# Sorting and the lists of packed rows two tiles ahead in a mean-embedding projection

## Chip, cores and metric

The kernel runs on one core of a Trainium2 chip. The metric is the device time of one execution in microseconds (us); lower is better. Profiles come from separate, profiled executions of the same program.

## What is computed

1024 users have 200 item ids each. An id below 12500 is valid. The rows of the embedding table (12500 x 512, float32) of the valid ids are averaged per user, and the averages are multiplied by a weight matrix (512 x 12500) and get a bias.

```python
valid = sequence_ids < emb_table.shape[0]              # sequence_ids: 1024 x 200, drawn up to 109962
safe_ids = jnp.where(valid, sequence_ids, 0)
seq_emb = emb_table[safe_ids] * valid[..., None].astype(emb_table.dtype)
denom = jnp.maximum(valid.sum(axis=1, keepdims=True).astype(seq_emb.dtype), 1.0)
user_repr = seq_emb.sum(axis=1) / denom                # 1024 x 512
logits = user_repr @ proj_w + proj_b                   # 1024 x 12500
```

About one id in nine is valid, so a user has some 23 valid ids.

## The kernel before, in words

*Tiles.* The users form 8 tiles of 128, one user per partition. For each tile VectorE sorts its ids (`sort`): four operations make keys in which a valid id is positive, and five rounds each take the eight largest keys (MAX8), turn them into row numbers, and strike them out. That gives up to 40 valid ids per user.

*Columns.* The first 26 sorted ids of a tile are its columns. GpSimd gathers one column (128 rows of 2 KB) per indirect DMA into a ring of 12 row buffers (`rows`). VectorE adds a column, masked, into `sums` (`add_column`); all columns of tile 0, the last eight of tile 1 and the last two of tile 2 are added by TensorE instead, by a product with a diagonal matrix (`sum_column`). A pair of ring buffers is used again when the columns in it have been added (`wait_used`).

*Packed rows.* The few valid ids beyond column 26 are packed, over the users of a tile, into one list of at most 128 rows. `choose` (VectorE) marks which list slots belong to which user, `list_rest` (TensorE) transposes the marks and moves values and places into a PSUM bank, `fill_slots` (VectorE) turns them into row numbers, `place` (ScalarE) copies the transposed marks to SBUF. GpSimd gathers the list (`rest_rows`) after column 13 of the tile, and `sum_rest` (TensorE) adds the rows to their users; `rest_share` (ScalarE) scales the result. Ids beyond 40 per user or 128 per list go through a branch that is not taken here.

*Mean.* `mean_of` (VectorE) makes a tile's mean, `turn` (TensorE) transposes it, `mean_high` and `mean_low` split it into a high and a low part.

*Units.* The weights come in blocks of 500 columns, loaded by SP, split by ScalarE (`w_high`) and VectorE (`w_low`); five split blocks are kept. A unit is one block times one tile: 12 matmuls (high x high, high x low, low x high, four each) into one of six PSUM banks. There are 200 units. `units` is the order: tile 0 starts alone with block 0, and tile t joins when the first `JOIN[t]` blocks have been used, at unit `joined[t]` = 0, 10, 22, 35, 51, 65, 81, 98. A unit's result is moved out by ScalarE (units below 65, `EARLY`, whose bias TensorE adds by one more matmul) or by VectorE (later ones, with the bias), and stored by SP.

*Order.* Every engine runs a fixed list. For each unit r, the loops of ScalarE, VectorE and TensorE write out what is due: splitting of blocks at `split_due`, columns at `column_due`, the last steps of a mean two or three units ahead of its join. Sort rounds of tile t+1 stand behind columns 1, 5, 9, 13 and 17 of tile t, the choosing for tile t+1 behind column 19 (column 15 of tile 1); tiles 1 and 2 are sorted before the loop. The list of tile t+1 is made at the join of tile t:

```python
if r in joined[:-1]:
    list_rest(t + 1)                        # TensorE, behind unit r
if r and r in joined[:-1]:
    fill_slots(joined.index(r) + 1)         # VectorE, at unit r
if r in joined[:-1]:
    place(joined.index(r) + 1)              # ScalarE, at unit r
```

On GpSimd a gather of packed rows stands behind column 13 and waits for its list: `pool.wait_ge(s_rest_index, t + 1)`. Engines learn of each other's progress by counting semaphores alone.

## Time and profile before

| | |
|---|---|
| time, median of 3 runs | 701.46 us (691.85 to 702.25) |
| profiled execution: span from its first to its last instruction (no other time of it is noted) | 706.5 us |
| TensorE matmuls busy | 638.1 us, 90% of the span |
| VectorE busy | 392.3 us, 56% |
| ScalarE busy | 152.0 us, 22% |
| GpSimd busy | 231.4 us, 33% |
| DMA | 155.73 MB, 220 GB/s over the span |
| mean granted TensorE clock | 0.951 of full |
| chain that ended last | TensorE 82%, "issue" 7%, unknown queue 4%, VectorE, DMA and ScalarE 2% each |

In the profile PE is TensorE's matmuls, PEld its weight loads, DVE VectorE, ACT ScalarE, POOL GpSimd, SP SyncE. L784 is line 784 of the kernel: the matmuls of the units. A busy PE is not PE at its peak, since matmuls overlap and their ends are modelled. "issue" is a wait that the profile can't explain, "remote" one that it puts down to something outside the core's own instructions; in both an engine may wait for a semaphore whose setting is recorded nowhere else.

### The profile page before, as it was taken

What the parts mean: (1) busy time and instruction counts of PE and PEld (TensorE: products, weight loads), DVE (VectorE), ACT (ScalarE), POOL (GpSimd) and SP (SyncE); (2) the same over time, 40 slices, a digit from 0 to 9 for tenths busy, and PEclk for the clock granted to TensorE, in tenths of its full rate; (3) what the DMA queues carried; (4) which work ended last, traced back from release to release, by engine and by line L of the source; (5) the groups of instructions that cost most, each with busy time, mean ns of one, the idle gap of its engine ahead of it and who ended that gap; (6) DMA issues with size and microseconds to landing.
All of it is one profiled execution on the core that took longest, in us unless ns stands there. A gap on an engine that the chain in (4) does not pass through costs nothing.

```text
span 706.5 us, 7460 instructions
## 1 busy us (share of the span) xinstructions
PE 638.1 (90%) x2629; PEld 490.3 (69%) x2629; DVE 392.3 (56%) x695; ACT 152.0 (22%) x181; POOL 231.4 (33%) x227
## 2 busy tenths in 40 slices
PE   1968596978979969959999999999999999999998
PEld 1326365756747747737887878888888888888886
DVE  7487954966936636924976864533333333434442
ACT  7504523415113314103102003210011111112110
POOL 6676573773743462751655500000000000000000
PEclk9979798999979989969999999999999999999999
DMA  9767994984966964964967925955545555566743
GB/s 317 261 244 257 386 370 133 342 273 134 315 202 181 310 188 149 363 196 135 326 208 238 322 102 184 304 169 158 162 158 174 160 174 178 165 216 197 210 148 109
DMA packets 75110, 155.73 MB, mean 220 GB/s; under 512 B 7975, under 2 KB 62450, under 8 KB 75066
## 3 DMA queue, kind: packets, MB, share of 16 engines
q1 hardware_dynamic: 57786, 107.73, 45.6%
q0 software_dynamic: 17280, 47.47, 21.2%
q8 instruction: 21, 0.34, 0.2%
q14 instruction: 23, 0.19, 0.1%
HBM read 113.14 MB, written 51.20 MB: 233 GB/s over the span
## 4 chain that ended last, share of the span: by engine, by line
PE 82%; issue 7%; another core or an unknown queue 4%; DVE 2%; DMA 2%; ACT 2%; POOL 0%; DVEq 0%; POOLq 0%; ACTq 0%
PE acc L784 74%; PE turned L740 4%; PE acc L789 2%; DMA rows<-in_L_rec_emb_table_dram,index 2%; PE turned L732 1%; ACT stage L397 1%; ACT w_hi L406 1%; PE turned L715 0%; POOL rows L339 0%; ACT rest_mean L423 0%; DMA ids_sb<-in_r_sequence_ids_dram 0%; DVE top L483 0%; DVE count L604 0%; DVE key L487 0%
## 5 line engine op out<-in xcount | busy, mean ns | idle before, releaser
L339 POOL DMA_INDIRECT rows<-in_L_rec_emb_table_dram,index x208 | 221.8, 1066 | 122.2 <-issue 64.8
L784 PE MATMUL acc<-w_hi,mean_hi 128*128 128x500 f32 x800 | 234.9, 415 | 19.2 <-issue 14.2
L784 PE MATMUL acc<-w_lo,mean_hi 128*128 128x500 f32 x800 | 220.7, 397 | 4.5 <-issue 4.5
L784 PE MATMUL acc<-w_hi,mean_lo 128*128 128x500 f32 x800 | 218.8, 395 | 3.3 <-issue 3.3
L784 PEld LDWEIGHTS acc<-w_hi,mean_hi 128*128 128x128 f32 x800 | 153.7, 193 | 54.7 <-issue 22.4
L592 DVE TENSOR_TENSOR stage<-acc,bias_sb 128x500 f32<-128x500 f32 x135 | 91.1, 677 | 180.3 <-PE acc L784 173.5
L784 PEld LDWEIGHTS acc<-w_lo,mean_hi 128*128 128x128 f32 x800 | 154.0, 193 | 39.4 <-issue 7.4
L784 PEld LDWEIGHTS acc<-w_hi,mean_lo 128*128 128x128 f32 x800 | 153.9, 192 | 36.2 <-issue 4.4
L530 DVE SCALAR_TENSOR_TENSOR sums<-rows,mask,sums 128x512 f32<-128x512 f32 x165 | 124.2, 752 | 9.4
L406 ACT ACTIVATE w_hi<-w_raw 128x2000 fp32r<-128x2000 f32 x39 | 72.9, 1875 | 230.6 <-PE acc L784 210.3
L397 ACT ACTIVATE stage<-acc 128x500 f32<-128x500 f32 x65 | 37.5, 587 | 140.3 <-remote 62.6
L578 DVE TENSOR_TENSOR w_lo<-w_raw,w_hi 128x1000 fp32r<-128x1000 f32 x39 | 46.6, 1194 | 14.2 <-ACT w_hi L406 14.2
L580 DVE TENSOR_TENSOR w_lo<-w_raw,w_hi 128x1000 fp32r<-128x1000 f32 x39 | 46.6, 1194 | 0.0
L567 DVE SCALAR_TENSOR_TENSOR mean<-sums,inv_count,rest_mean 128x512 f32<-128x512 f32 x8 | 6.0, 751 | 54.9 <-ACT rest_mean L423 45.1
L789 PE MATMUL acc<-bias_sb,pick 89*128 89x500 bf16 x65 | 26.0, 400 | 1.8 <-issue 1.8
L339 POOL DMA_INDIRECT rest_rows<-in_L_rec_emb_table_dram,rest_index x8 | 8.1, 1008 | 50.1 <-DVE sums L530 47.4
L423 ACT ACTIVATE rest_mean<-turned,inv_count 128x512 f32<-128x512 f32 x8 | 5.5, 688 | 87.4 <-PE turned L732 59.0
L740 PE MATMUL turned<-rows,diags_at_lo 128*128 128x512 f32 x22 | 15.0, 800 | 6.2 <-DMA rows<-in_L_rec_emb_table_dram,index 5.5
L483 DVE MAX8 top<-key 128x8 f32<-128x200 f32 x40 | 14.6, 366 | 8.9 <-issue 5.0
L789 PEld LDWEIGHTS acc<-bias_sb,pick 89*128 89x128 bf16 x65 | 6.9, 106 | 18.2 <-issue 18.2
L740 PE MATMUL turned<-rows,diag 128*128 128x512 f32 x20 | 11.1, 694 | 7.7 <-DMA rows<-in_L_rec_emb_table_dram,index 7.7
L740 PEld LDWEIGHTS turned<-rows,diags_at_lo 128*128 128x128 f32 x22 | 4.5, 235 | 15.7 <-DMA rows<-in_L_rec_emb_table_dram,index 13.5
(101 smaller groups left out, 195.2 us busy)
## 6 DMA issues: line engine op xcount, KB each, us to landing
w_raw<-in_L_rec_proj_w_dram SPq DMA_DIRECT2D x39, 1000.0 KB
out_dram<-stage SPq DMA_DIRECT2D x72, 500.0 KB
out_dram<-stage SPq DMA_DIRECT2D x56, 250.0 KB
bias_sb<-in_L_rec_proj_b_dram SPq DMA_DIRECT2D x29, 250.0 KB
raw_at_hi<-in_L_rec_proj_w_dram SPq DMA_DIRECT2D x4, 1000.0 KB
raw_at_lo<-in_L_rec_proj_w_dram SPq DMA_DIRECT2D x4, 1000.0 KB
rows<-in_L_rec_emb_table_dram,index POOLq DMA_INDIRECT x208
ids_sb<-in_r_sequence_ids_dram SPq DMA_DIRECT2D x1, 700.0 KB, 4.3
```

Of the source, the lines that this page charges most:

```text
L339: return pool.indirect_dma_start(out=dst, out_offset=None, in_=table, in_offset=bass.IndirectOffsetOnAxis(ap=column, axis=0), bounds_check ...
L397: nc.scalar.activation(stage[:, g % STAGE, r - stores[g][0]], acc[:, r % BANKS, 0:BW], ACT.Copy).then_inc(s_moved_early, 1)
L406: nc.scalar.activation(w_hi[:, q % SPLIT], raw(q), ACT.Copy).then_inc(s_w_hi, 1)
L483: dve.max(eight, key[:]).then_inc(s_sort, 1)
L530: dve.scalar_tensor_tensor(sums[:], rows[:, c % ROWS], mask[:, t, j:j + 1], sums[:], ALU.mult, ALU.add).then_inc(s_summed, 1)
L578: dve.tensor_tensor(w_lo[:, q % SPLIT, 0:half], raw(q)[:, 0:half], w_hi[:, q % SPLIT, 0:half].bitcast(F32), ALU.subtract)
L580: dve.tensor_tensor(w_lo[:, q % SPLIT, half:], raw(q)[:, half:], w_hi[:, q % SPLIT, half:].bitcast(F32), ALU.subtract).then_inc(s_w_lo, 1)
L592: dve.tensor_tensor(stage[:, g % STAGE, r - stores[g][0]], acc[:, r % BANKS, 0:BW], bias_sb[:, i % BIAS], ALU.add).then_inc(s_moved, 1)
L732: nc.tensor.matmul(turned[:], placed[:, t % PLACED], rest_rows[:], start=t > 0, stop=t >= len(ON_PE)).then_inc(s_rest, 1)
L740: nc.tensor.matmul(turned[:], diagonal_of(c), rows[:, c % ROWS], start=j == 0, stop=j == FAST - 1).then_inc(s_added, 1)
L784: last = nc.tensor.matmul(bank, first, second, start=part + k == 0, stop=part == 2 and k == K - 1 and r >= EARLY)
L789: last = nc.tensor.matmul(bank, pick[:, q % NB:q % NB + 1].to_broadcast([BIAS_ROWS, P]), bias_parts, start=False, stop=True)
```

## The change

Sorting and choosing move from one tile ahead to two: `sort_ahead` puts the rounds of tile t+2 behind columns 0, 3, 6, 9 and 12 of tile t and the choosing for tile t+2 behind column 15, from tile 1 on. The list of tile t is made two units after the join of tile t-2 (`listed` = 2, 12, 24, 37, 53, 67 for tiles 2 to 7), not at the join of tile t-1; the list of tile 1 is made between the columns of tile 0, in a PSUM bank of its own (`second_list`). `sum_rest` waits for the next tile's list to have been copied out, since the list lies in the bank that it writes. Ahead of the loop VectorE splits blocks 0 and 1 before it sorts tile 1, blocks 2 and 3 before it sorts tile 2, and ScalarE makes the high part of block 1 before most of tile 0's diagonals.

```diff
--- before.py
+++ after.py
@@ -38,7 +38,7 @@
     MORE = -(-(SEQ - FAST) // TOP)
     KEY_OPS = 4
     SORT_OPS = KEY_OPS + 2 * ROUNDS
-    SORT_NEXT, SELECT_NEXT = (1, 5, 9, 13, 17), 19
+    SORT_NEXT, SELECT_NEXT, LIST_AFTER = (0, 3, 6, 9, 12), 15, 2
     TURN_AHEAD, MEAN_AHEAD, REST_AHEAD, SUM_AHEAD = 1, 3, 3, 3
     RAW_AT, PARTS_AT = 2, 3
     VALUES, PLACE, TOTALS, BEFORE = P, P + REST, 2 * P, 2 * P + 2 * TILES
@@ -75,6 +75,8 @@
     late_first = [min(r for r, (x, _) in enumerate(units) if x == q and r >= EARLY) for q in late]
     late_last = [max(r for r, (x, _) in enumerate(units) if x == q) for q in late]
 
+
+    listed = [None, None] + [joined[t - 2] + LIST_AFTER for t in range(2, TILES)]
 
     pe_columns = [range(*ON_PE[t]) if t < len(ON_PE) else range(0) for t in range(TILES)]
     by_pe = [j in pe_columns[t] for t in range(TILES) for j in range(FAST)]
@@ -188,7 +190,7 @@
         sums = ctx.enter_context(nc.psum_tensor("sums", [P, HID], F32))
         overs = sums[0:1]
 
-        first_list = acc[:, BANKS - 1]
+        first_list, second_list = acc[:, BANKS - 1], acc[:, BANKS - 2]
 
         s_ids0 = sem("first_ids_loaded")
         s_ids = sem("ids_loaded")
@@ -268,7 +270,7 @@
             return first_diags[c] if c < FAST else diag[:, nth[c] % DIAGS]
 
         def list_of(t):
-            return turned if t else first_list
+            return (first_list, second_list)[t] if t < 2 else turned
 
         @block.sync
         def _(sp):
@@ -431,20 +433,21 @@
             act.wait_ge(s_masks, 2)
             for c in pe_columns[0][0:8]:
                 diagonal(c)
+            w_high(1)
             act.wait_ge(s_bias_raw, 16 * len(PART_AT))
             nc.scalar.activation(bias_parts, bias_raw, ACT.Copy).then_inc(s_bias_hi, 1)
             for c in pe_columns[0][8:]:
                 diagonal(c)
             place(0)
-            w_high(1)
             w_high(2)
             w_high(3)
+            place(1)
             rest_share(0)
             mean_high(0)
             w_high(4)
             for r in range(UNITS):
-                if r in joined[:-1]:
-                    place(joined.index(r) + 1)
+                if r - 1 in listed:
+                    place(listed.index(r - 1))
                 if r + TURN_AHEAD in joined[1:]:
                     mean_high(joined.index(r + TURN_AHEAD))
                 for t in range(1, TILES):
@@ -539,6 +542,13 @@
                 dve.scalar_tensor_tensor(select[:], slots[:], before[:, t:t + 1], select[:], ALU.is_ge,
                                          ALU.mult).then_inc(s_select, 1)
 
+            def sort_ahead(c):
+                t, j = divmod(c, FAST)
+                if t + 2 < TILES and j in SORT_NEXT:
+                    sort(t + 2, SORT_NEXT.index(j))
+                if t + 2 < TILES and j == SELECT_NEXT:
+                    choose(t + 2)
+
             def fill_slots(t):
 
                 dve.wait_ge(s_listed, t + 1)
@@ -654,8 +664,13 @@
             dve.wait_ge(s_count, 16)
             dve.tensor_copy(need[:], rounds_f[:]).then_inc(s_need, 1)
             dve.wait_ge(s_need, 1)
+            w_low(0)
+            w_low(1)
             for r in range(ROUNDS):
                 sort(1, r)
+            choose(1)
+            w_low(2)
+            w_low(3)
             dve.wait_ge(s_bias_hi, 1)
             dve.tensor_tensor(bias_parts[low], bias_raw[low], bias_parts[low], ALU.subtract)
             dve.tensor_tensor(bias_raw[lowest], bias_raw[lowest], bias_parts[lowest], ALU.subtract).then_inc(s_bias_parts, 1)
@@ -664,25 +679,22 @@
             dve.wait_ge(s_bias_parts, 2)
             dve.tensor_tensor(bias_parts[lowest], bias_raw[lowest], bias_parts[lowest], ALU.subtract).then_inc(
                 s_bias_parts, 1)
-            w_low(0)
-            choose(1)
-            w_low(1)
-            sum_further(0)
-            w_low(2)
             for r in range(ROUNDS):
                 sort(2, r)
+            sum_further(0)
+            fill_slots(1)
+            choose(2)
             mean_of(0)
-            w_low(3)
             mean_low(0)
+            w_low(4)
             for c in range(FAST, FAST + 4):
                 add_column(c)
-            fill_slots(1)
-            w_low(4)
+                sort_ahead(c)
             for r in range(UNITS):
                 if r >= EARLY:
                     move_out(r)
-                if r and r in joined[:-1]:
-                    fill_slots(joined.index(r) + 1)
+                if r - 1 in listed:
+                    fill_slots(listed.index(r - 1))
                 for q in range(SPLIT, LOADS):
                     if split_due[q] == r:
                         w_low(q)
@@ -692,11 +704,7 @@
                 for c in range(FAST, COLS):
                     if not by_pe[c] and column_due(c) == r and c >= FAST + 4:
                         add_column(c)
-                        t, j = divmod(c, FAST)
-                        if 1 < t and t + 1 < TILES and j in SORT_NEXT:
-                            sort(t + 1, SORT_NEXT.index(j))
-                        if t + 1 < TILES and j == (SELECT_NEXT if t > 1 else 15):
-                            choose(t + 1)
+                        sort_ahead(c)
                 for t in range(1, TILES):
                     if r + MEAN_AHEAD == joined[t]:
                         sum_further(t)
@@ -718,8 +726,8 @@
             def list_rest(t):
 
                 pe.wait_ge(s_select, 2 * t + 2)
-                if t:
-                    pe.wait_ge(s_mean_lo, t)
+                if t > 1:
+                    pe.wait_ge(s_mean_lo, t - 1)
                 place_in = list_of(t)
                 nc.tensor.transpose(place_in[:, 0:P], select[:], ident[:])
                 nc.tensor.matmul(place_in[:, VALUES:VALUES + REST], select[:], top[:, t, FAST:SORTED], start=True, stop=True)
@@ -727,7 +735,7 @@
                                  start=True, stop=True).then_inc(s_listed, 1)
 
             def sum_rest(t):
-                pe.wait_ge(s_placed, t + 1)
+                pe.wait_ge(s_placed, min(t + 2, TILES) if t else 1)
                 pe.wait_ge(s_rest_rows, 16 * (t + 1))
                 nc.tensor.matmul(turned[:], placed[:, t % PLACED], rest_rows[:], start=t > 0,
                                  stop=t >= len(ON_PE)).then_inc(s_rest, 1)
@@ -751,6 +759,8 @@
             pe.wait_ge(s_count, 14)
             list_rest(0)
             for c in pe_columns[0]:
+                if c == FAST - 3 * CH:
+                    list_rest(1)
                 if c == FAST - CH:
                     sum_rest(0)
                 sum_column(c)
@@ -771,6 +781,8 @@
                     pe.wait_ge(s_w_lo, q + 1)
                 if r >= BANKS:
                     wait_moved(pe, r - BANKS + 1)
+                if r == BANKS - 2:
+                    pe.wait_ge(s_placed, 2)
                 bank = acc[:, r % BANKS, 0:BW]
                 if r == joined[t]:
                     pe.wait_ge(s_mean_hi, t + 1)
@@ -783,8 +795,8 @@
                         first, second = ((hi, high), (hi, low), (lo, high))[part]
                         last = nc.tensor.matmul(bank, first, second, start=part + k == 0,
                                                 stop=part == 2 and k == K - 1 and r >= EARLY)
-                if r in joined[:-1]:
-                    list_rest(t + 1)
+                if r in listed:
+                    list_rest(listed.index(r))
                 if r < EARLY:
                     last = nc.tensor.matmul(bank, pick[:, q % NB:q % NB + 1].to_broadcast([BIAS_ROWS, P]), bias_parts,
                                             start=False, stop=True)
```

## Rows read from the trace of the kernel before

**Rows 1.** Page, part 2: granted TensorE clock in tenths, 40 slices of the span.
```profile
PEclk9979798999979989969999999999999999999999
```

**Rows 2.** Waits of PE: line, what ended them, total us, times, longest.
```profile
PE acc L784 <- issue: 22.0, 16, 5.9
PE turned L740 <- DMA rows<-in_L_rec_emb_table_dram,index: 13.2, 4, 7.7
```

**Rows 3.** Waits of POOL, same columns.
```profile
POOL rows L339 <- DVE sums L530: 49.3, 20, 12.0
POOL rest_rows L339 <- DVE sums L530: 47.4, 6, 10.2
```

**Rows 4.** Timeline of POOL, tile 2: start, us, engine, line, operation, [idle before <-releaser].
```profile
109.85 1.00 POOL L339 DMA_INDIRECT rows<-in_L_rec_emb_table_dram,index  x1 [0.31 <-issue]
120.53 1.00 POOL L339 DMA_INDIRECT rest_rows<-in_L_rec_emb_table_dram,rest_index  x1 [9.69 <-DVE sums L530]
...
127.21 1.94 POOL L339 DMA_INDIRECT rows<-in_L_rec_emb_table_dram,index  x1 [0.30 <-issue]
```

**Rows 5.** Timeline of PE around joins 1 and 2.
```profile
103.47 0.60 PE L715 MATMUL turned<-ident,mean 128*128 128x128 f32 x4
...
105.72 1.07 PE L784 MATMUL acc<-w_hi,mean_lo 128*128 128x500 f32 x4
...
112.91 2.00 PE L784 MATMUL acc<-w_hi,mean_hi 128*128 128x500 f32 x4 [5.89 <-issue]
...
162.28 1.76 PE L784 MATMUL acc<-w_hi,mean_hi 128*128 128x500 f32 x4 [4.70 <-ACT mean_hi L412]
```

**Rows 6.** Timeline of ACT at join 1 and ahead of join 4.
```profile
112.17 0.60 ACT L412 ACTIVATE mean_hi<-turned 128x512 fp32r<-128x512 f32 x1 [5.01 <-remote]
...
259.37 0.59 ACT L397 ACTIVATE stage<-acc 128x500 f32<-128x500 f32 x1 [14.62 <-remote]
```

**Rows 7.** Timeline of POOL, ends of two runs, start of one.
```profile
157.81 1.00 POOL L339 DMA_INDIRECT rows<-in_L_rec_emb_table_dram,index  x1 [0.30 <-issue]
...
237.90 1.00 POOL L339 DMA_INDIRECT rows<-in_L_rec_emb_table_dram,index  x1 [6.41 <-DVE sums L530]
...
260.07 1.00 POOL L339 DMA_INDIRECT rows<-in_L_rec_emb_table_dram,index  x1 [0.30 <-issue]
```

**Rows 8.** Timeline of DVE, from the sort of tile 1 to mean 1.
```profile
19.18 0.26 DVE L469 TENSOR_SCALAR shift<-ids_sb 128x200 f32<-128x200 int32 x1
...
36.05 0.67 DVE L660 TENSOR_TENSOR bias_sb<-bias_sb 25x500 bf16<-25x500 f32 x1 [1.64 <-remote]
...
38.58 1.23 DVE L578 TENSOR_TENSOR w_lo<-w_raw,w_hi 128x1000 fp32r<-128x1000 f32 x1
...
40.84 0.27 DVE L537 TENSOR_SCALAR select<-slots,through 128x128 f32<-128x128 f32 x1
...
47.71 0.26 DVE L469 TENSOR_SCALAR shift<-ids_sb 128x200 f32<-128x200 int32 x1
...
53.97 0.75 DVE L567 SCALAR_TENSOR_TENSOR mean<-sums,inv_count,rest_mean 128x512 f32<-128x512 f32 x1
...
65.13 0.22 DVE L545 TENSOR_SCALAR rank<-turned,own_slot 128x1 f32<-128x1 f32 x1 [4.36 <-remote]
...
101.53 0.75 DVE L567 SCALAR_TENSOR_TENSOR mean<-sums,inv_count,rest_mean 128x512 f32<-128x512 f32 x1 [7.43 <-issue]
```

**Rows 9.** Timeline of POOL, column 20 of tile 0, column 18 of tile 1.
```profile
36.91 1.36 POOL L339 DMA_INDIRECT rows<-in_L_rec_emb_table_dram,index  x1 [3.03 <-PE turned L740]
...
78.45 1.00 POOL L339 DMA_INDIRECT rows<-in_L_rec_emb_table_dram,index  x1 [0.30 <-issue]
```

**Rows 10.** Timeline of SP's queue: weight loads.
```profile
40.95 3.17 SPq L278 DMA_DIRECT2D w_raw<-in_L_rec_proj_w_dram  x2
```

**Rows 11.** Busy time of 20 to 40 us: engines, PEclk, DMA share, GB/s.
```profile
20.00:40.00 20.00, 16.34 (x36) 5.93 (x34) 8.76 (x28) 6.89 (x9) 12.93 (x14) 0.99 0.59 195
```

**Rows 12.** Timeline of DVE ahead of join 7.
```profile
418.42 0.68 DVE L592 TENSOR_TENSOR stage<-acc,bias_sb 128x500 f32<-128x500 f32 x1 [2.16 <-PE acc L784]
```

## The prediction, made before the changed kernel ran

> **What bounds the kernel now.** I read the page first, in its slices of 17.7 us: TensorE's granted clock is below full in six of the first eighteen and in none after them [rows 1]. So TensorE has pauses in the first 320 us alone, and a change in the sorting and gathering can act only on what it loses there. The view of waits by engine names that loss: 22.0 us of matmuls that wait for "issue", and 13.2 us of column sums that wait for gathered rows, 7.7 us of it in one piece [rows 2]. It is the start of the pipeline, and then one stall around each join (the unit where a new tile's mean is first used).
>
> Next I asked what GpSimd waits for, since it issues all gathers. Two groups stand out: 47.4 us in six waits before the gather of the packed rows (tiles 2 to 7), and 49.3 us in twenty waits before ordinary gathers; both end by column sums of VectorE [rows 3]. The first is what the change attacks: after column 13 of tile 2, GpSimd stands still for 9.69 us, because the list of that tile is made only at its join [rows 4].
>
> Third, what happens at a join. The transposes of tile 1's mean are recorded on TensorE at 103.47 [rows 5], but ScalarE, which copies them, starts at 112.17 [rows 6], and TensorE's first unit of the new tile at 112.91, after 5.89 us idle [rows 5]. GpSimd had issued fourteen gathers one after the other until 110.85 [rows 4]; what TensorE had finished was seen 1.3 us after that run ended. At tile 4 the same: a run of 18 gathers from 237.90 to 261.07, each 1.3 us after the one before [rows 7], and in it ScalarE waits 14.62 us for a unit's end, until 259.37 [rows 6]. So in this trace TensorE's counts reach the other engines late whenever gathers follow each other without a break, and a **break in the gathers** is what frees the join. GpSimd's idle time is then not all loss, and to remove a wait of GpSimd can cost at a join.
>
> **The change part by part.** Durations are from the profiled execution, span 706.5 us.
>
> *Start (tile 0).* Before, VectorE begins to sort tile 1 at 19.18 and gets to the bias at 36.05; the same five rounds for tile 2 take 6.26 us (47.71 to 53.97) [rows 8]. So about 16.87 - 6.26 = 10.6 us of it are waits. The change puts the subtractions of weight blocks 0 and 1 there, each about 2.3 us (two halves of 1.2 us), which wait for nothing but ScalarE. Ahead of the first mean stand newly one more block (2.3), the filling of list 1 (four operations of 0.2) and the choosing of tile 2 (two of about 0.3) [rows 8], 3.7 us in all. If all waits stay, the mean of tile 0 comes 3.7 us later than 53.97; if they go, VectorE is early and the gathers decide. Those lose 3.03 us before column 20, where GpSimd waits for TensorE's count [rows 9], and they then meet two weight loads of 1 MB each on SP's queue, which blocks 0 and 1 release from 40.95 on [rows 10]. The change sends these two out after 21, into a stretch where the DMA engines are busy 0.59 of the time [rows 11]; but the loads that blocks 2 and 3 release then come near 40, so I credit no relief. I take -3.0 (the wait of column 20), bounds -6 (twice that, if the last gathers land early too) and +3.7.
>
> Here the Trainium skill speaks against the change. What the trace shows: most gathers last 1.00 us, and the one at 127.21, beside a block's subtraction, 1.94 us [rows 4]; a block thus costs GpSimd about 0.9 us, hidden behind TensorE's own column sums at that time. The Trainium skill's page "SBUF — State Buffer", section "Who interferes with whom", says that a VectorE instruction with two inputs in SBUF and a GpSimd instruction that reads SBUF shut each other out for a whole instruction. By it the two blocks would hold the gathers of tile 0 for all of their time.
>
> *Tile 1.* All of a sort (6.3 us) now lies between the columns of tile 1. VectorE had 7.43 us idle ahead of mean 1 [rows 8], which covers it. Newly ScalarE waits at unit 3 for the filling of list 2, which stands behind the subtraction of block 6 and the columns 4 to 7 on VectorE; behind ScalarE's wait are the high part of block 7 and the moving out of unit 3, and behind these TensorE, which needs block 7 four units later. I cost it at nothing; without that slack it is one block, 2.3 us. The packed rows of tile 1 no longer wait, but column 18, for which TensorE waited 7.7 us, was issued at 78.45 [rows 9] after column 7 had been added, since the ring holds 12 rows; that add still stands behind block 6, and now behind one more sort round. I take 0, bounds -5 and +4.
>
> *Join 1.* The packed rows of tile 2 are issued without a wait, so the run can go on past column 13; against that, VectorE now starts a sort between columns 0 and 1 of the next tile (about 2.3 us: keys and one round), and column 12 must wait for column 1. One makes the run longer by 1.3 to 2.6 us, the other breaks it. I take half of the stall of 5.89, -3.0; bounds -8 (with the half-speed unit behind it) and +2.6.
>
> *Join 2.* The run ends at 158.81 with column 13 of tile 3 [rows 7], and TensorE's stall of 4.70 us ends at 162.28 [rows 5]. With the sort ahead of column 1, columns 12 and 13 (2.6 us) fall out of this run: -2.6, bounds -4.7 and +1.3.
>
> *Join 3.* Columns 14 to 17 of tile 3 come earlier by its wait for the list, one of the six [rows 3], but column 18 has to wait for column 7, which is behind block 15 as before. What is left is about one gather's spacing (1.3 us, [rows 7]): -1.3, bounds -3 and 0.
>
> *Joins 4 to 7.* The gather at 237.90 waits 6.41 us for column 9 of tile 4 [rows 7], which stands behind block 20 before and after. The run of 18 that follows is neither shorter nor earlier, so the stall stays: 0, bounds -5 and +2.6 for both together. From tile 6 on VectorE moves out each unit: the one that it starts on at 418.42 had to be waited for, 2.16 us [rows 12], and the last column and mean of tile 7 stand right behind it. It keeps step with TensorE, so earlier rows gain nothing: 0.
>
> List 1 and list 2 on TensorE (three small matmuls each, under 1 us) move ahead of column 20 and behind unit 2: 0, as the first stands where column 20 is awaited anyhow. The sum of packed rows waits newly for the next tile's list to be copied out; that is due 3 to 10 units earlier: 0; a copy that came too late would cost TensorE up to a unit, 2.9 us.
>
> **Sum:** -3.0 + 0 - 3.0 - 2.6 - 1.3 = -9.9 us, 706.5 to 696.6. The runs' median is 701.46, 0.7% under that span; scaled, 701.46 x 696.6 / 706.5 = 691.6 us.
>
> **The rivals.**
> *A, the wait changes its name.* The waits for lists go, and GpSimd waits for the ring of 12 rows instead, whose slots VectorE frees at the same times. For: the second group of waits is as large as the first already [rows 3], and all my terms but the first hang on this. Time: 701 (697 to 706).
> *B, longer runs, slower.* If GpSimd, no longer stopped at column 14, carries on with packed rows and two columns at joins 1 to 5, TensorE's counts come 3 gathers of 1.3 us later at each: 5 x 3.9 = 19.5 us at most, half of it where the ring stops the run: 711 to 721. It decides if columns 14 and 15 follow column 13 without a break. Against: the sort put ahead of column 1.
> *C, the shared port.* By a full hold, blocks 0 and 1 keep the gathers of tile 0 back by 4.6 rather than 1.8 us: the start's -3.0 becomes about 0, time 694.6. The gather at 127.21 [rows 4], lengthened by 0.9 us beside a block of 2.3, speaks for a part of it only. A full hold is what the Trainium skill's "SBUF — State Buffer", "Who interferes with whom", would make of it.
> *D, the joins come free.* With breaks at joins 1 to 3 the stalls go wholly: 5.89 + 4.70 [rows 5], for join 3 a third of the other 16.1 us of issue waits [rows 2], 5.4, and the unit behind each at half the granted clock, in which four matmuls take 2.00 and not 1.07 us [rows 5], 3 x 3 x 0.93 = 8.4. That is 24.4 us: 677.
>
> **How the numbers follow.** Forecast (684 to 697, likeliest 691.6) 0.42, A 0.25, B 0.13, C 0.06, D 0.14. Two per cent, about what a measurement of this kernel can tell, is 14 us: faster needs under 687.4, which holds D and a good third of the forecast, 0.31; slower needs over 715.5, half of B and the chance that several terms end at their upper bounds, 0.10; the rest, 0.59, is no change. The range takes in the forecast, A and C, the near edge of B (711) short of 2 us and D (677) short of 1: 678 to 709, which leaves B and half of D out.
>
> **What would show it.** Right: no wait of GpSimd before packed rows from tile 1 on, the first unit near 53, weight loads 4 and 5 issued near 22, stalls at joins 1 and 2 shorter, those at joins 4 and 5 as before, and waits for column sums larger than 49.3 us. Wrong: VectorE's sort of tile 1 still ending near 36 with two blocks put ahead of it (the first unit then near 59); runs of gathers over 18 long; or TensorE held at unit 5 to 7 by a block whose subtraction is late.

## The result, and the profile after

The changed kernel takes 711.77 us (median of 4 runs, 710.63 to 713.10), the kernel before 701.66 in the same comparison: a ratio of 1.019, 95% interval 1.0153 to 1.0226. Ratios, here and below, go by the runs in the faster of a kernel's two states alone, and so are not the quotients of the medians. The changed kernel is slower by 1.5 to 2.3%, where the prediction had 691.6 us and a range up to 709. Its profiled execution has a span of 709.9 us. That of before (706.5) is longer than every other execution of its kernel noted here (up to 704.2): the two spans lie 3.4 us apart, the medians 10.1, so that some 7 us of what the stages below gain on it are no gain on a usual execution.

The granted clock of the changed kernel (page, part 2, 40 slices of 17.7 us), which answers to [rows 1]; below 9 in eight of the first nineteen slices and in none after:

```profile
PEclk9996989898796998998999999999999999999999
```

Waits of PE and of POOL in the changed kernel (line, what ended them, total us, times, longest), which answer to [rows 2, 3]. L796 is what was L784, L748 what was L740, L341 what was L339; L723 transposes a mean:

```profile
PE acc L796 <- issue: 20.9, 22, 2.4
PE turned L748 <- DMA rows<-in_L_rec_emb_table_dram,index: 11.6, 9, 4.2
PE turned L723 <- issue: 9.9, 2, 9.1
...
POOL rows L341 <- DVE sums L533: 93.6, 29, 10.0
...
POOL rest_rows L341 <- issue: 2.4, 8, 0.3
```

The change does what it says: GpSimd's 47.4 us ahead of the packed rows [rows 3] are gone, 2.4 us in eight waits are left. And nearly all of them are back in the other group, which went from 49.3 to 93.6 us: GpSimd now waits for the ring. TensorE's pauses put to "issue" are as large as before, and a new one of 9.1 us stands ahead of the first mean.

Three stretches of the changed kernel's timeline (start, us, engine, line, operation, idle before and releaser). First the start, which answers to [rows 8 to 10]:

```profile
19.13 1.20 DVE L588 TENSOR_TENSOR w_lo<-w_raw,w_hi 128x1000 fp32r<-128x1000 f32 x1
...
21.47 2.59 SPq L280 DMA_DIRECT2D w_raw<-in_L_rec_proj_w_dram  x2
...
36.38 0.99 POOL L341 DMA_INDIRECT rows<-in_L_rec_emb_table_dram,index  x1 [0.31 <-issue]
...
58.60 1.00 POOL L341 DMA_INDIRECT rows<-in_L_rec_emb_table_dram,index  x1 [0.31 <-issue]
69.11 1.00 POOL L341 DMA_INDIRECT rows<-in_L_rec_emb_table_dram,index  x1 [9.51 <-DVE sums L533]
...
46.98 1.88 PE L748 MATMUL turned<-rows,diags_at_lo 128*128 128x512 f32 x4
57.99 1.11 PE L723 MATMUL turned<-ident,mean 128*128 128x128 f32 x4 [9.13 <-issue]
60.73 2.00 PE L796 MATMUL acc<-w_hi,mean_hi 128*128 128x500 f32 x4 [1.63 <-issue]
...
56.46 0.69 ACT L425 ACTIVATE rest_mean<-turned,inv_count 128x512 f32<-128x512 f32 x1 [9.32 <-remote]
```

VectorE is early (blocks 0 and 1 from 19.13 on), the two loads go out at 21.47, and column 20 no longer waits (0.31 in place of 3.03 us). But so GpSimd issues 39 gathers from 5.8 to 59.6 without a gap, most of them 1.3 us apart. TensorE's column sums are recorded as done at 48.86; ScalarE reads their result only at 56.46, and the first unit starts at 60.73.

Second, join 2 and what follows it. Columns 0 to 17 and the packed rows of tile 3 go out in one run from 152.29 to 176.81 (its last gather stands here; columns 24 and 25 of tile 2 go ahead of them without a break, from 149.48), where before a run ended at 158.81 [rows 7]:

```profile
162.60 1.25 PE L796 MATMUL acc<-w_hi,mean_hi 128*128 128x500 f32 x4
...
171.61 0.39 PE L796 MATMUL acc<-w_hi,mean_hi 128*128 128x500 f32 x1 [1.74 <-issue]
172.31 0.38 PE L796 MATMUL acc<-w_hi,mean_hi 128*128 128x500 f32 x1 [0.31 <-issue]
173.73 0.76 PE L796 MATMUL acc<-w_hi,mean_hi 128*128 128x500 f32 x1 [1.04 <-issue]
175.14 0.58 PE L796 MATMUL acc<-w_hi,mean_hi 128*128 128x500 f32 x1 [0.64 <-issue]
...
182.55 2.22 PE L796 MATMUL acc<-w_hi,mean_hi 128*128 128x500 f32 x4
...
175.81 1.00 POOL L341 DMA_INDIRECT rows<-in_L_rec_emb_table_dram,index  x1 [0.30 <-issue]
185.82 1.97 POOL L341 DMA_INDIRECT rows<-in_L_rec_emb_table_dram,index  x1 [9.01 <-DVE sums L533]
```

Join 2 itself is fine (162.60, no wait), but towards the end of the run TensorE goes on by single matmuls with pauses between them: unit 24 takes 10.94 us, from 171.61 to 182.55, in place of 2.96 before. Third, join 3, which lies in a run of 19 gathers from 197.01 to 221.61 (shown from column 0 of tile 4 on):

```profile
202.37 1.00 POOL L341 DMA_INDIRECT rows<-in_L_rec_emb_table_dram,index  x1 [0.46 <-issue]
...
220.61 1.00 POOL L341 DMA_INDIRECT rest_rows<-in_L_rec_emb_table_dram,rest_index  x1 [0.30 <-issue]
...
211.85 0.60 PE L723 MATMUL turned<-ident,mean 128*128 128x128 f32 x4
...
225.20 2.00 PE L796 MATMUL acc<-w_hi,mean_hi 128*128 128x500 f32 x4 [3.56 <-ACT mean_hi L414]
...
221.15 0.59 ACT L399 ACTIVATE stage<-acc 128x500 f32<-128x500 f32 x1 [12.96 <-remote]
...
224.46 0.59 ACT L414 ACTIVATE mean_hi<-turned 128x512 fp32r<-128x512 f32 x1
```

The mean's transposes are recorded at 211.85 and read at 224.46. Two things thus happen in a run: TensorE itself pauses, and what it has finished is taken up late. In the trace's semaphore events three of TensorE's counts of units come at 176.53, 179.44 and 179.57, 6.7 to 9.7 us behind the records of its matmuls and the last two 0.13 us apart; of the 451, 134 and 72 recorded counts of VectorE, ScalarE and GpSimd none is over 0.02 us late.

A late count also keeps back the gathers that come next. ScalarE waits 14.97 us for the count of 176.53 and only then makes the high part of a block; VectorE waits 12.46 us for that part, and column 7 of tile 3, for whose slot column 18 waits, is added behind it:

```profile
176.56 0.59 ACT L399 ACTIVATE stage<-acc 128x500 f32<-128x500 f32 x1 [14.97 <-remote]
...
180.00 1.86 ACT L408 ACTIVATE w_hi<-raw_at_lo 128x2000 fp32r<-128x2000 f32 x1
181.97 1.20 DVE L588 TENSOR_TENSOR w_lo<-raw_at_lo,w_hi 128x1000 fp32r<-128x1000 f32 x1 [12.46 <-ACT w_hi L408]
```

In the kernel before, column 18 of tile 3 and column 0 of tile 4 went out 10 and 14 us earlier:

```profile
175.72 1.94 POOL L339 DMA_INDIRECT rows<-in_L_rec_emb_table_dram,index  x1 [0.30 <-issue]
...
188.00 1.00 POOL L339 DMA_INDIRECT rows<-in_L_rec_emb_table_dram,index  x1 [0.31 <-issue]
```

The stages by the start of the first unit of each tile (PE's timeline; us from the one before). The third column belongs to an experiment below:

| stage | before | changed | two gaps |
|---|---|---|---|
| to the first unit | 56.2 | 60.7 | 58.2 |
| join 1 | 56.7 | 54.1 | 51.8 |
| join 2 | 49.4 | 47.8 | 45.4 |
| join 3 | 51.6 | 62.6 | 41.5 |
| join 4 | 59.5 | 58.0 | 49.8 |
| join 5 | 55.6 | 50.4 | 46.9 |
| joins 6 and 7 | 96.3 | 94.9 | 95.2 |

### The profile page after: what moved, and what is told of

It reads as the page before. It is cut to its first block, busy times and chain, and to the rows that moved or that the text cites. A ratio compares the mean times of both kernels' runs of the same rounds, so it can differ in the third digit from the quotient of the medians.

```text
span 709.9 us, 7463 instructions
## 1 busy us (share of the span) xinstructions
PE 642.3 (90%) x2629; PEld 490.6 (69%) x2629; DVE 393.4 (55%) x695; ACT 152.3 (21%) x181; POOL 227.6 (32%) x227
## 3 DMA queue, kind: packets, MB, share of 16 engines
q0 software_dynamic: 17280, 47.47, 22.0%
## 4 chain that ended last, share of the span: by engine, by line
PE 82%; issue 7%; DVE 4%; DMA 3%; another core or an unknown queue 3%; ACT 1%; DVEq 0%; ACTq 0%
PE acc L796 75%; PE turned L748 4%; DMA rows<-in_L_rec_emb_table_dram,index 3%; PE acc L801 2%; DVE sums L533 1%; PE turned L740 1%; PE turned L723 1%; ACT w_hi L408 1%; ACT stage L399 0%; DVE w_lo L590 0%; DVE key L490 0%; DVE top L486 0%; DMA ids_sb<-in_r_sequence_ids_dram 0%; DVE count L614 0%
## 5 line engine op out<-in xcount | busy, mean ns | idle before, releaser
L341 POOL DMA_INDIRECT rows<-in_L_rec_emb_table_dram,index x208 | 217.9, 1048 | 175.2 <-DVE sums L533 93.6
L796 PE MATMUL acc<-w_hi,mean_hi 128*128 128x500 f32 x800 | 238.0, 419 | 11.7 <-issue 8.0
L796 PE MATMUL acc<-w_hi,mean_lo 128*128 128x500 f32 x800 | 220.9, 397 | 9.6 <-issue 9.3
L796 PE MATMUL acc<-w_lo,mean_hi 128*128 128x500 f32 x800 | 220.8, 397 | 3.8 <-issue 3.6
L796 PEld LDWEIGHTS acc<-w_hi,mean_hi 128*128 128x128 f32 x800 | 155.3, 196 | 48.3 <-issue 16.0
L796 PEld LDWEIGHTS acc<-w_hi,mean_lo 128*128 128x128 f32 x800 | 153.8, 192 | 43.6 <-issue 11.9
L796 PEld LDWEIGHTS acc<-w_lo,mean_hi 128*128 128x128 f32 x800 | 154.2, 193 | 39.8 <-issue 7.7
L748 PE MATMUL turned<-rows,diags_at_hi 128*128 128x512 f32 x30 | 15.8, 665 | 3.2 <-DMA rows<-in_L_rec_emb_table_dram,index 3.2
L748 PE MATMUL turned<-rows,diag 128*128 128x512 f32 x20 | 12.3, 740 | 6.6 <-DMA rows<-in_L_rec_emb_table_dram,index 6.6
L588 DVE TENSOR_TENSOR w_lo<-raw_at_lo,w_hi 128x1000 fp32r<-128x1000 f32 x4 | 4.8, 1197 | 24.1 <-ACT w_hi L408 24.1
L582 DVE TENSOR_TENSOR mean_lo<-turned,mean_hi 128x512 fp32r<-128x512 f32 x8 | 5.5, 688 | 19.8 <-ACT mean_hi L414 14.8
L723 PE MATMUL turned<-ident,mean 128*128 128x128 f32 x32 | 5.5, 298 | 11.2 <-issue 9.9
```

Of the source, the lines that this page charges most:

```text
L341: return pool.indirect_dma_start(out=dst, out_offset=None, in_=table, in_offset=bass.IndirectOffsetOnAxis(ap=column, axis=0), bounds_check ...
L588: dve.tensor_tensor(w_lo[:, q % SPLIT, 0:half], raw(q)[:, 0:half], w_hi[:, q % SPLIT, 0:half].bitcast(F32), ALU.subtract)
L723: last = nc.tensor.transpose(turned[:, k * P:(k + 1) * P], mean[:, k * P:(k + 1) * P], ident[:])
L748: nc.tensor.matmul(turned[:], diagonal_of(c), rows[:, c % ROWS], start=j == 0, stop=j == FAST - 1).then_inc(s_added, 1)
L796: last = nc.tensor.matmul(bank, first, second, start=part + k == 0, stop=part == 2 and k == K - 1 and r >= EARLY)
```

## The experiments

**Theory L**: what the changed kernel lost is the gap that the old wait put into the gathers; in long runs of gathers TensorE pauses and its counts come late. **Rivals**: the wait for a unit of TensorE ordered something else; the new order of the start is at fault; the ring, the pace of the gathers or the bytes that they move are what counts. Each ratio is to the kernel before, run beside it on the same chip (medians 698.8 to 704.0), with its 95% interval. In the expectations the time of a unit is counted up to its start, from the start of the one before.

**Parts undone.** The old wait alone (e3), the old order of the start alone (e4), both (e8):

```diff
                         pool.wait_ge(s_rest_index, t + 1)
+                        if t:
+                            pool.wait_ge(s_product, joined[t - 1] + 1)
```

In e4, ScalarE's high part of block 1 goes back behind the diagonals of tile 0, VectorE's subtractions of blocks 0 to 2 behind the sort of tile 1 and that of block 3 behind the first mean, as before.

> The changed kernel, but the gather of packed rows of tile t waits again for the unit at which tile t-1 joins, so that GpSimd stops behind column 13 as it did before; lists and sorts stay two tiles ahead. Theory L: the break at the joins comes back, units 13, 24, 25 and 35 lose their pauses, the late start (4.5 us) stays; 698 to 706. Rival R: a wait more can't help; 711 to 716.

Measured: 698.57 us, ratio 0.9963 (0.9931 to 0.9995). One wait gives the whole loss back, and GpSimd's 6.9 us ahead of tile 3's packed rows return with it. TensorE's pauses put to "issue" don't go:

```profile
172.14 1.00 POOL L341 DMA_INDIRECT rest_rows<-in_L_rec_emb_table_dram,rest_index  x1 [6.92 <-DVE sums L535]
```

```profile
PE acc L798 <- issue: 21.3, 12, 8.4
```

What comes back lies where the wait stands: units 23 to 25 take 9.3 us in place of 21.4 (8.8 before), units 11 to 13 9.3 in place of 15.9 (8.9), and the first unit is as late as in the changed kernel (61.48).

> The changed kernel with the order of VectorE and ScalarE before the loop as it was: blocks 0 to 2 are split behind the sort of tile 1, block 3 behind mean 0; sorts and lists stay ahead. Theory L: the break at column 20 of tile 0 comes back and the first unit starts at about 56 and not 60.7, the later joins stay long; 705 to 709. Rival R: most of the loss was made at the start by VectorE's moved work, and it comes back; 700 to 703.

Measured: 709.86 us, 1.0144 (1.0117 to 1.0170). Column 20 waits 3.07 us again and the first unit is at 58.21 instead of 60.73: by the medians the start is 2 of the 10 us, but the interval overlaps that of the changed kernel.

> The changed kernel with both the old wait ahead of the packed gather and the old order of the start; sorting, lists and the lists' banks stay as changed. The two alone gave 698.6 and 709.9 beside 711.8. If they add up: 696 to 698 us, faster than before by 0.4 per cent. If the old start lengthens the runs of the first tiles as it did alone: 698 to 701.

Measured: 696.45 us, 0.9959 (0.9925 to 0.9993): by the medians the two add up, though the ratio can't be told from that of e3, and what else the change moves is worth some 0.4%, between 0.1 and 0.75.

**Is it the gap, and how long must it be?** First a gap after every sixth gather, by a wait until that gather has landed, in the changed kernel (e2) and in that of before (e5):

```diff
                     gather(rows[:, c % ROWS], index[:, t, j:j + 1]).then_inc(s_rows[c % ROWS], 16)
+                    if c % 6 == 5:
+                        pool.wait_ge(s_rows[c % ROWS], 16 * (c // ROWS + 1))
```

> The changed kernel, with one thing added: after every sixth gather GpSimd waits until that gather has landed, so that no run of gathers is longer than six (before: up to 20 between waits). Theory L (long runs: TensorE's counts are seen late while gathers follow each other without a break): the late counts at the start, in units 11 to 13, 24 and 25, 35 and 48 go, some 25 to 40 us of TensorE's pauses; 675 to 695 us against 711.8. Rival R (the ring and VectorE's moved work set the pace, the length of runs doesn't matter): 35 waits of some 2 us each only slow the gathers; 712 to 725.

> The kernel before, with GpSimd waiting for every sixth gather to land. Theory L: its own stalls at joins 1 to 5 (some 33 us, and the slow clock behind them) go for the most part; 665 to 690. Rival R: the gathers get slower and nothing else changes; 702 to 715.

Measured: 749.62 us, 1.0696 (1.0659 to 1.0733), and 743.36, 1.0626 (1.0606 to 1.0645). Both far off what theory L expected. Waits of POOL and PE in e2:

```profile
POOL rows L341 <- DMA rows<-in_L_rec_emb_table_dram,index: 80.3, 16, 7.8
...
PE turned L725 <- DVE mean L579: 49.0, 6, 13.5
PE turned L750 <- DMA rows<-in_L_rec_emb_table_dram,index: 39.7, 8, 15.2
```

TensorE's units wait nowhere for "issue" now, so the gaps do what the theory says of them; but GpSimd pays 80.3 us at 16 of the 34 places, its gathers fall behind, and column sums and means wait for rows. The next ones put the gap at one place only, ahead of the packed rows: a wait for the gather issued three before (e6), four short fills of [128, 64] in a chain (e7), and twenty of them (e10, ahead of the wait for the list); the edit of e7:

```diff
+                        for k in range(4 if t >= 1 else 0):
+                            if k or t > 1:
+                                pool.wait_ge(s_idle, 4 * (t - 1) + k)
+                            pool.memset(idle[:], 0.0).then_inc(s_idle, 1)
+                        if t >= 1:
+                            pool.wait_ge(s_idle, 4 * (t - 1 + 1))
                         alone()
                         gather(rest_rows[:], rest_index[:, t:t + 1]).then_inc(s_rest_rows, 16)
```

> The changed kernel, where GpSimd, ahead of the gather of packed rows of tiles 1 to 7, waits until the gather issued three before it has landed: a break of some 1 to 5 us at one place of each tile, which has nothing to do with a unit of TensorE. If the breaks in the runs of gathers are what the changed kernel lost (theory L), about all of the loss comes back, as with the old wait: 697 to 704 us. If the old wait helped because it waited for a unit of TensorE, or because the packed rows came later in the order of things (rival), this gives 709 to 714.

> The changed kernel with four short fills of 64 numbers per partition on GpSimd, each waiting for the one before, ahead of the gather of packed rows of tiles 1 to 7: a break of about 1 us that waits for nothing but GpSimd. Theory L with any gap in the issues being enough: 697 to 704 us. If a gap must be long, as the waits of 4.6 to 6.9 us with the old wait were, or if it is the wait for TensorE that counts: 707 to 713.

> The run with four short fills, with twenty in place of four and nothing else: by the 1.67 us that four took with what lies around them and 0.20 us for each, GpSimd issues no gather for some 4.9 us ahead of the packed one of tiles 1 to 7. If the runs need a long gap (theory L with a length: 0.9 to 1.2 us of idle time let no late count through, 2.9 us and more did): 697 to 703 us, the counts of units 12, 13, 24 and 25 in time. If only a wait for a unit of TensorE helps, at any length: 708 to 713.

Measured: 712.49 (1.0205, 1.0146 to 1.0264), 708.10 (1.0113, 1.0075 to 1.0152) and 698.47 us (0.9994, 0.9968 to 1.0020). The gap of tile 2 in e6, and in e10, on POOL's timeline:

```profile
118.84 0.99 POOL L341 DMA_INDIRECT rest_rows<-in_L_rec_emb_table_dram,rest_index  x1 [1.01 <-issue]
```

```profile
117.72 4.13 POOL L357 MEMSET idle<- 128x64 f32 x20
122.75 1.00 POOL L343 DMA_INDIRECT rest_rows<-in_L_rec_emb_table_dram,rest_index  x1 [0.90 <-POOL idle L357]
```

A gap of 1.0 us in a run does nothing, one of 1.7 a little, one of 5.0, which waits for nothing but GpSimd itself, all that the old wait did (units 23 to 25 take 9.3 us here too). The rival by which a unit of TensorE had to be awaited falls.

**Two gaps a tile.** Runs of 18 to 21 also cross from tile to tile, so a second gap goes ahead of column 4 of tiles 2 to 7: with the old start (e11, fourteen fills; e16, seven), on the kernel before, which has its own wait at the packed rows (e12), with the old wait and the old start (e13), with the new start and a gap ahead of column 20 of tile 0 (e14), and with three more in tiles 0 and 1 and the old start (e17); the edit of e11 without the old start:

```diff
+            gaps = [(t, j) for t in range(2, TILES) for j in (4, REST_AT)]
             for t in range(TILES):
                 for j in range(FAST):
                     c = FAST * t + j
+                    if (t, j) in gaps:
+                        at = 14 * gaps.index((t, j))
+                        for k in range(14):
+                            if at + k:
+                                pool.wait_ge(s_idle, at + k)
+                            pool.memset(idle[:], 0.0).then_inc(s_idle, 1)
+                        pool.wait_ge(s_idle, at + 14)
```

> The changed kernel with the old order of the start and two gaps of some 3.7 us (fourteen fills) in each of tiles 2 to 7, ahead of the gather of column 4 and of the packed one. Theory L: the runs of 18 to 20 gathers become runs of 8 to 10, units 35, 48, 63 and 64, which took 12.6, 11.0, 8.4 and 5.3 us with the old wait and the old start, come to 4 to 6 each: 683 to 693 us, faster than both kernels. If the gaps cost TensorE its rows: 700 to 720.

> The kernel before with a gap of some 3.7 us ahead of the gather of column 4 of tiles 2 to 7; its wait ahead of the packed gather stays. Theory L: it too loses time to late counts, at units 34 (11.3 us), 49 (10.1), 61 and 62 (9.6, 9.3), and gains 6 to 14 of it: 686 to 694 us. If only the changed kernel suffers from the runs: 699 to 704.

> The changed kernel with the old wait and the old start, and a gap of some 3.7 us ahead of the gather of column 4 of tiles 2 to 7. Beside the run without the gap (696.5) theory L gives 682 to 691 us: units 35 and 48 lose their 12.6 and 11.0 us for 4 to 6. If these two long units have another cause: 695 to 700.

Measured: 671.33 us (0.9624, 0.9588 to 0.9661), 678.31 (0.9704, 0.9652 to 0.9756) and 676.24 (0.9664, 0.9613 to 0.9716). All three beat the lower end of what theory L expected, and e11 beats both kernels, the one before by 27 us. Join 3 in e11:

```profile
191.83 2.87 POOL L357 MEMSET idle<- 128x64 f32 x14
195.61 1.00 POOL L343 DMA_INDIRECT rows<-in_L_rec_emb_table_dram,index  x1 [0.90 <-DVE sums L540]
...
193.65 0.66 PE L733 MATMUL turned<-ident,mean 128*128 128x128 f32 x4 [1.24 <-DVE mean L587]
...
196.91 1.25 PE L806 MATMUL acc<-w_hi,mean_hi 128*128 128x500 f32 x4
...
194.50 0.61 ACT L424 ACTIVATE mean_hi<-turned 128x512 fp32r<-128x512 f32 x1
```

From the transposes to ScalarE's copy 0.85 us, where it was 12.6; the unit after it runs its first four matmuls in 1.25 us, not 2.00: the granted clock is 1.00 from 155.4 to 197.0, in the changed kernel 0.82 from 163 to 226. GpSimd spends 12 times 3.8 us on gaps and waits 18.0 us in place of 93.6 for column sums of VectorE: the gaps lie for the most part where it would have waited anyhow.

> The run with two gaps a tile (671.3), with seven fills in place of fourteen: gaps of some 2.3 us. Between 1.7 us, which did little, and 3.8, which did all: if about 2 us are enough, 669 to 674; if not, 680 to 695 with late counts at some joins.

> The changed kernel as it is, with its new start, and gaps of some 3.8 us ahead of the gathers of column 20 of tile 0 and of column 4 and the packed rows of tiles 2 to 7. The first gap stands where GpSimd paused by itself before (3 us, for the sum of column 8 to 11). If the late first unit (60.7 against 56.2) came from that pause's loss: first unit at 56 to 58.5, 670 to 674 us. If the new order of the start itself is later: first unit at 60 to 62, 673 to 677.

> The run with two gaps a tile (671.3), with three more of the same length: ahead of column 10 of tile 0 and of column 4 and the packed rows of tile 1. In tile 1 TensorE waits for rows, so a later gather can cost; theory L gives something back at the first unit (58.2) and at units 6 and 7 (12.0 and 10.2 us): 664 to 672. If the rows of tiles 0 and 1 are what binds there: 672 to 680.

Measured: e16 675.23 us (0.9643, 0.9587 to 0.9699), so 2.3 us at two places are level with 3.8; its runs spread from 667.5 to 679.2. e14 681.83 (0.9726, 0.9694 to 0.9757): its first unit is at 53.66, where the prediction had it, but the next run of gathers, from 40.15 to 71, holds unit 3, which takes 10.59 us, and join 1 comes at 114.34, later than in e11 (109.97). e17 674.20 (0.9630, 0.9589 to 0.9672): nothing gained over e11 by more gaps in the first two tiles; unit 5 takes 16.3 us in place of 12.0.

**Gap, pace, ring or bytes.** A fill ahead of every gather from tile 2 on (e15); 8 ring buffers for 12 (e9); an eighth of the bytes in each gather, in the changed kernel (e18) and in that of before (e19):

```diff
+                    if t >= 2:
+                        pool.memset(idle[:], 0.0).then_inc(s_idle, 1)
+                        pool.wait_ge(s_idle, c - 2 * FAST + 1)
                     gather(rows[:, c % ROWS], index[:, t, j:j + 1]).then_inc(s_rows[c % ROWS], 16)
```

```diff
-                    out=dst, out_offset=None, in_=table,
+                    out=dst[:, 0:64], out_offset=None, in_=table.rearrange("i (a b) -> (i a) b", b=64),
```

> The changed kernel with one short fill, waited for, ahead of every gather of a column of tiles 2 to 7: gathers some 2.1 us apart in place of 1.3, and no long gap. If what the counts need is a gap of some length (1.0 to 1.2 us of idle time in one place gave nothing): units ahead of joins 2 to 4 still take 6 to 13 us, 705 to 725. If it is the pace of the gathers, the share of time in which GpSimd issues: the counts come in time, 675 to 695.

Measured: 723.24 us, 1.0307 (1.0276 to 1.0338). The time is what "a gap of some length" expected, the trace says otherwise. All waits of PE in e15:

```profile
PE turned L728 <- DVE mean L582: 47.0, 6, 10.9
PE turned L753 <- DMA rows<-in_L_rec_emb_table_dram,index: 20.9, 8, 9.3
PE acc L759 <- DVE stage L626: 12.2, 1, 12.2
PE acc L737 <- DVE select L547: 1.3, 1, 1.3
PE acc L801 <- ACT mean_hi L419: 0.8, 1, 0.8
PE acc L763 <- DVE fits L642: 0.5, 1, 0.5
```

Not one ends in "issue", and no count of a unit is late but the last of the kernel. So gathers 1.96 us apart, as they are from tile 2 on, don't hold TensorE's units at all, without any long gap; the time goes elsewhere, as GpSimd is now too slow for the means (47.0 us). By this, what counts is how much room the issues leave, not the one long gap as such.

> The changed kernel with 8 instead of 12 buffers for gathered rows, so that GpSimd can issue fewer gathers ahead of TensorE. Theory L: runs of 18 to 20 gathers shrink to 8 to 14, the late counts ahead of joins 1 to 4 go, 698 to 707 us. Rival, that the buffers' depth is what feeds the column sums: they wait for rows more often, 715 to 735 us.

Measured: 703.66 us, 1.0093 (1.0054 to 1.0131). With four buffers fewer the kernel is 8 us faster than the changed one. Unit 9 starts 11.2 us later (120.44 against 109.22), for want of rows; but ahead of column 18 of tiles 2 and 3 only 11 gathers follow each other, and from unit 9 to the end it takes 22 us less.

> The changed kernel, where each gather moves 256 bytes per partition in place of 2048, out of other places of the table; the number of gathers, their order and all waits stay, and the rest of each row keeps its old contents (so the means are of other numbers). If it is GpSimd's issuing that makes TensorE's counts late, a run of gathers 1.3 us apart costs what it did: units 13, 25, 35, 48 and 63 still take 6 to 13 us, 704 to 713 us. If it is the gathered bytes that TensorE's counts wait behind, these units come to 3 to 5 us each: 675 to 695.

> The kernel before with the same short gathers. With issuing as the cause it keeps its distance to the changed one, 694 to 703 us, the changed one slower by 8 to 13. With the bytes as the cause both fall, and the changed one is level with it or faster: 680 to 695.

Measured: 714.41 us (1.0157, 1.0115 to 1.0199) and 701.57 (0.9969, 0.9928 to 1.0010). The queue of gathers (page, part 3: packets, MB, share of 16 engines) and PE's largest wait in e18:

```profile
q0 software_dynamic: 6912, 5.96, 4.2%
```

```profile
PE acc L796 <- issue: 21.8, 20, 2.4
```

5.96 MB in place of 47.47, and nothing changes: 21.8 us of pauses, units of 8 to 12 us at the same places or one unit earlier, 12.8 us between the two kernels. It is not the bytes that the gathers carry. What is left is GpSimd's issuing, or something that goes with each gather's 128 rows, whose number stayed; the runs don't part these two. The gathers last 1.04 us with short rows and 1.05 with long ones. The Trainium skill's page "DMA: Bandwidth & Descriptors", section "SWDGE vs HWDGE vs iDMA", says that for such a transfer a core of GpSimd computes the descriptors in software; the trace agrees in that an issue costs the same for an eighth of the bytes.

## Why the prediction was wrong

**What bounds the kernel** was read rightly: TensorE's counts come late in runs of gathers, and a gap in them frees a join. That is now shown (e11, e15), and it is worth more than I saw: 20 us in the kernel before with one more gap a tile (e12). The old wait was such a gap as well, but what it kept free were the units behind a join (e3, e10).

**The step that failed** is, in the sum, the term of join 3: -1.3 forecast, +11.0 measured. The term of the start failed beside it: -3.0 forecast, +4.5 measured. Behind the terms of joins 1 and 2 stood a break: I let the new sort ahead of column 1 break the run ("column 12 must wait for column 1"). There is no such break. The columns 12 to 17 follow with 0.3 us between them in tiles 2 and 3. Column 1 had been added in time, and the run ends only at column 18, whose slot VectorE frees late. Rival B's condition, that columns 14 and 15 follow column 13 without a break, came true, and its time (711 to 721) with it; I gave it 0.13. The way to that time was another: B put 3.9 us on each of joins 1 to 5, and the stages show the loss at join 3 and the start alone, so that its number is in part luck.

Term by term, from the stages: join 1 came at -2.6 (forecast -3.0) and join 2 at -1.6 (-2.6). That these are near is luck, as the break did not come. In join 2's stage two larger parts cancel: units 11 and 12, in the tail of the run that covers join 1, take 7.0 us longer, and units 20 and 21 take 7.2 us less, as the run that covers join 2 now begins at 149.48 and not at 120.53 [rows 4]. Join 3 came at +11.0 (-1.3). I had looked at a run only up to its join, and so put the units behind the join at nothing: units 23 to 25 take 21.4 us in place of 8.8, held by the tail of tile 3's run, which before had its gap just there, from 158.81 [rows 7] to 169.05. That is the whole of the +11.0: with the wait back (e3) or a gap at its place (e10) they take 9.3 us. At the join itself nothing was won or lost. Column 18 of tile 3 waits for the ring until 185.82, where it went out at 175.72, since the count that its slot hangs on was itself late; so the run of tile 4, which began at 188.00, now begins at 202.37 and covers the join; but units 33 and 34 take 16.5 us, before 16.4. Joins 4 and 5 came at -1.4 and -5.2 (0), joins 6 and 7 at -1.4 together (0); the long execution of before has a part in that.

**The start** was forecast at -3.0 and came at +4.5. Its own steps held: VectorE was early, the loads went out at 21.47, column 20 waited no more. What I didn't see is that the wait at column 20 was a gap as well. With a gap put there by hand (e14) the first unit is at 53.66, 2.6 us earlier than before; without it, at 60.73. But the gain isn't kept to join 1 in e14 either (114.34, before 112.91).

**Rival A** described GpSimd's waits rightly (nearly all of the 47.4 us changed their name) and was no guide to the time. **Rival C**: the gathers beside blocks 0 and 1 took 1.77 and 1.92 us instead of 1.00, a third beside blocks 2 and 3 1.92, so 2.6 us in all for subtractions that last about 9. By the full hold that the Trainium skill's "SBUF — State Buffer", "Who interferes with whom", states it would have been all of their time; the measurement shows a part. **Rival D** (677, "the joins come free") is about what gaps at the right places give (671 to 682), not what the change gives; and D counted joins 1 to 3 alone, where two gaps (e11) also gain 9.7 and 8.7 us at joins 4 and 5.

**The signs** named ahead: those of the mechanics came (no wait ahead of packed rows from tile 1 on, loads near 22, waits for column sums above 49.3), but the first unit near 53 did not (60.73); of a wrong forecast one sign came, runs of gathers over 18 long (39 at the start, then 21, 21 and 19).

## What to carry to other kernels

A wait on an engine that is off the critical path can be a gap that others live on. Before removing it, look at what the engine will do in its place without a pause, and follow the trace to the end of that run and not only to the place in question. When an engine's pauses are put to "issue", look for what another engine does without a break at that time; a few us of fills there are a cheap test, and here a better kernel than either.

## What was not expected of the hardware

While GpSimd issues indirect gathers 1.30 us apart, TensorE, some 10 to 15 gathers into the runs at joins 1 to 3 of the changed kernel, goes on by single matmuls with pauses of 0.3 to 1.7 us, and its counts come up to 11.6 us late; VectorE's and ScalarE's don't. With gathers 1.96 us apart (e15) no unit waits for "issue"; with gaps of 2.3 or 3.8 us twice in 27 gathers the units' waits put to "issue" fall from 20.9 us to 0.8 and 1.6 (e16, e11), and no count of a unit is over 3.3 us late in the part that gathers; a gap of 1.0 us in a run of 21 (e6) leaves 16.5 us. The bytes don't matter (6 or 47 MB). Length isn't all of it: in the kernel before, the gathers from 120.53 to 158.81, 27 of them, left TensorE alone until about 147; some of these were held to 1.94 us beside subtractions [rows 4], which may have acted as gaps. That was not tried. Nor do the runs show by which way the gathers reach TensorE.
